# Expert regions zeroed at the start by 17 transfers, and nine expert tiles listed from three groups' counts

### What is the reference?

```python
h = tok_ref(...)                                  # embedding, conv, gate, layer norms
h = h + attn_ref(layernorm(h), Wq, Wk, Wv)        # thresholded attention
xf = layernorm(h)                                 # 2048 tokens x 128
logits = xf @ Wr + br                             # 16 experts
topk_w, topk_idx = top_k(softmax(logits), 2)
topk_w = topk_w / max(topk_w.sum(-1), 1e-9)
for e in range(16):                               # 128 -> 256 -> 128
    o = gelu(xf @ W1[e] + b1[e]) @ W2[e] + b2[e]
    y = y + combine[:, e:e+1] * o
out = h + (xf + y)
```

### What does the change do?

The zeros no longer follow the counts. VectorE writes a zero block of 17 rows a partition at the start, and SyncE then issues 16 transfers that fill whole regions (2176 rows of 528 bytes each) and one for the dummy rows, ahead of the loads of the expert weights. GpSimd waits for all of them before the first group's scatters. The table is made twice: after three groups' counts for the first nine full tiles (EARLY = 9), placed in VectorE's program ahead of the fourth group's choice, and after all counts for the other 23 and the tails. Loads of the nine wait for the scatters of three groups only; the others wait for the fourth group's too. The 24 constant matmuls are gone. The exponentials of the router's weights move behind the expert tiles, the sum of `h1` and the staged rows into expert steps 9 to 12, and the GELU table is loaded at the start.

```diff
+    EARLY_GROUPS = GROUPS - 1
+    EARLY = TOPK * EARLY_GROUPS * N // P - (EXPERTS - 1)
+    LATE = FULL - EARLY
+    X1 = EXPERTS + 1
...
-        def zero_fill(eng, e):
-
-            n = eng.value_load(count_i[0:1, e:e + 1], min_val=0, max_val=T)
-            eng.dma_start(slots[bass.ds(n + e * REGION, P), :], zero_rows[:]).then_inc(zeros_out, 16)
...
+            sp.wait_ge(zeros_ready, 2)
+            for e in range(EXPERTS):
+                sp.dma_start(slots[e * REGION:(e + 1) * REGION, :].rearrange("(p r) c -> p r c", p=P),
+                             zero_rows[:]).then_inc(zeros_out, 16)
+            sp.dma_start(slots[DUMMY:SLOTS, :], zero_rows[:, 0, :]).then_inc(zeros_out, 16)
...
-            sp.wait_ge(consts_ready, 2)
-            sp.dma_start(slots[DUMMY:DUMMY + P, :], zero_rows[:]).then_inc(dummy_out, 16)
-
-            sp.wait_ge(count_ready, 1)
-            for e in range(EXPERTS // 2):
-                zero_fill(sp, e)
-
 
             sp.wait_ge(table_ready, 1)
-            sp.wait_ge(dummy_out, 16)
+            sp.wait_ge(early_rows_out, 16 * TOPK * GS * EARLY_GROUPS)
             for j in range(TILES):
                 u = j % U
+                if j == EARLY:
+                    sp.wait_ge(table_ready, 2)
                 if j < FULL:
                     row = sp.value_load(tile_row[0:1, j:j + 1], min_val=0, max_val=DUMMY)
                 else:
                     row = sp.value_load(tail_row[0:1, j - FULL:j - FULL + 1], min_val=0, max_val=DUMMY - P)
-                if j == 0:
-                    sp.wait_ge(rows_out, 16 * TOPK * SEQS)
-                if j == FULL:
-                    sp.wait_ge(zeros_out, 16 * EXPERTS)
+                if j == EARLY:
+                    sp.wait_ge(late_rows_out, 16 * TOPK * GS * (GROUPS - EARLY_GROUPS))
                 if j >= U:
...
             def scatter_rows(s, g):
+                if g == 0:
+                    pool.wait_ge(zeros_out, 16 * (EXPERTS + 1))
                 pool.wait_ge(staged, g + 1)
                 pool.wait_ge(slots_ready, g + 1)
                 for k in range(TOPK):
                     pool.indirect_dma_start(
                         out=slots, out_offset=bass.IndirectOffsetOnAxis(
                             ap=slot_of[:, g, k, s:s + 1].bitcast(U32), axis=0),
-                        in_=stage[:, k, g, s, :], in_offset=None).then_inc(rows_out, 16)
+                        in_=stage[:, k, g, s, :], in_offset=None).then_inc(
+                            early_rows_out if g < EARLY_GROUPS else late_rows_out, 16)
...
+            act.wait_ge(consts_ready, 2)
+            act.activation(gelu_of_one[:], ones_row[:, 0:1], ACT.Gelu)
...
-            act.wait_ge(count_ready, 1)
-            for e in range(EXPERTS // 2, EXPERTS):
-                zero_fill(act, e)
-
-
-            act.wait_ge(shifted_ready, 1)
-            act.activation(exps[:], shifted[:], ACT.Exp)
-            act.activation(top_exps[:], top_shifted[:], ACT.Exp).then_inc(exp_ready, 1)
-            act.activation(gelu_of_one[:], ones_row[:, 0:1], ACT.Gelu)
...
+            act.wait_ge(shifted_ready, 1)
+            act.activation(exps[:], shifted[:], ACT.Exp)
+            act.activation(top_exps[:], top_shifted[:], ACT.Exp).then_inc(exp_ready, 1)
...
+            dve.memset(zero_rows[:, :, 0:D], 0.0).then_inc(zeros_ready, 1)
+            dve.memset(zero_rows[:, :, D:ROW].bitcast(I32), NOWHERE).then_inc(zeros_ready, 1)
...
+            def list_tiles(late):
+
+                at, tiles = (slice(EARLY, FULL), LATE) if late else (slice(0, EARLY), EARLY)
+                dve.wait_ge(count_psum, late + 1)
+                link(dve.tensor_copy(count_i[:, late, :], table_bank[late][:, 128:128 + EXPERTS]))
+                link(dve.tensor_scalar(tiles_i[:, late, :], count_i[:, late, :], P.bit_length() - 1, None,
+                                       ALU.logical_shift_right))
+                link(dve.tensor_copy(tiles_f[:, late, 0:EXPERTS], tiles_i[:, late, :]))
+                if late:
+                    dve.scalar_tensor_tensor(out=tail_row[:], in0=tiles_f[:, 1, 0:EXPERTS], scalar=float(P),
+                                             in1=region_at[:, 0:EXPERTS], op0=ALU.mult, op1=ALU.add)
+                    link(dve.tensor_tensor(left[:], tiles_f[:, 1, :], taken[:], ALU.subtract))
+                    link(dve.tensor_tensor_scan(upto[:, 1, :], left[:], zeros_e[:], 0.0, ALU.add, ALU.add))
+                else:
+                    link(dve.tensor_tensor_scan(upto[:, 0, :], tiles_f[:, 0, :], zeros_e[:], 0.0, ALU.add, ALU.add))
+                    link(dve.tensor_scalar(most[:], upto[:, 0, :], float(EARLY), None, ALU.min))
+                    dve.tensor_copy(taken[:, 0:1], most[:, 0:1])
+                    dve.tensor_tensor(taken[:, 1:X1], most[:, 1:X1], most[:, 0:EXPERTS], ALU.subtract)
+
+                every = [P, tiles, EXPERTS]
+                dve.tensor_tensor(done_before[:, at, :], tile_id[:, at].unsqueeze(2).broadcast_to(every),
+                                  upto[:, late, 0:EXPERTS].unsqueeze(1).broadcast_to(every), ALU.is_ge)
+                link(dve.tensor_tensor(behind_f[:, late, :], tiles_f[:, late, :], upto[:, late, :], ALU.subtract))
+                link(dve.scalar_tensor_tensor(out=begin_at[:, late, :], in0=behind_f[:, late, :], scalar=float(P),
+                                              in1=region_at[:], op0=ALU.mult, op1=ALU.add))
+                link(dve.tensor_tensor(skip_rows[:, late, :], begin_at[:, late, 1:X1], begin_at[:, late, 0:EXPERTS],
+                                       ALU.subtract))
+                dve.tensor_tensor(skipped[:, at, :], done_before[:, at, :],
+                                  skip_rows[:, late, :].unsqueeze(1).broadcast_to(every), ALU.mult)
+                link(dve.tensor_reduce(tile_expert[:, at], done_before[:, at, :], AX_X, ALU.add))
+                last = dve.tensor_scalar(tile_onehot[:, at], tile_expert[0:EXPERTS, at], part_id[0:EXPERTS, :], None,
+                                         ALU.is_equal)
+                if late:
+                    last = dve.tensor_copy(tile_onehot[:, FULL:], ident[0:EXPERTS, 0:EXPERTS])
+                last.then_inc(onehot_tile, 1)
+                link(dve.tensor_reduce(tile_skip[:, at], skipped[:, at, :], AX_X, ALU.add))
+                dve.tensor_scalar(tile_w[:, at], tile_expert[:, at], float(EXPERTS - 1), None, ALU.min)
+                link(dve.scalar_tensor_tensor(out=tile_row_f[:, at], in0=tile_id[:, at], scalar=float(P),
+                                              in1=tile_skip[:, at], op0=ALU.mult, op1=ALU.add))
+                dve.tensor_scalar(tile_row[:, at], tile_row_f[:, at], begin_at[:, late, 0:1], float(DUMMY), ALU.add,
+                                  ALU.min).then_inc(table_ready, 1)
+
+            def bias_table(late):
+
+                at = slice(EARLY, TILES) if late else slice(0, EARLY)
+                dve.wait_ge(b1_psum, late + 1)
+                dve.tensor_copy(tile_b1[:, :, at], table_bank[late][:, 256:256 + 2 * TILES].rearrange(
+                    "p (c j) -> p c j", c=2)[:, :, at]).then_inc(b1_ready, 1)
...
+            dve.wait_ge(w1_in, 16)
+            dve.wait_ge(table_ready, 1)
+            for j in range(WB):
+                load_expert(j)
+                copy_w1(j)
+            bias_table(0)
+            list_tiles(1)
+            bias_table(1)
             largest = top8[:, :, 0:1]
             dve.tensor_tensor(shifted[:], logits[:], largest.broadcast_to([P, GROUPS * GS, EXPERTS]), ALU.subtract)
             dve.tensor_tensor(top_shifted[:], top8[:, :, 0:TOPK], largest.broadcast_to([P, GROUPS * GS, TOPK]),
                               ALU.subtract).then_inc(shifted_ready, 1)
-
-
-            dve.wait_ge(h1_ready, GROUPS)
-            for g in range(GROUPS):
-                last = dve.tensor_tensor(by_seq(h0[:, g, :]), by_seq(h1[:, g, :]), stage[:, 0, g, :, 0:D], ALU.add)
-            link(last)
+            dve.wait_ge(fb_in, 32)
+
+            experts(load_expert=lookup, add_b2=add_b2, copy_w1=later, base=base)
...
-                if g == GROUPS - 1:
-                    pe.wait_ge(slots_ready, GROUPS)
-                    pe.matmul(bank[7][:, 128:128 + EXPERTS], ones_b[:], chosen_sum[:, GROUPS, :],
+                if g >= EARLY_GROUPS - 1:
+                    late = g - (EARLY_GROUPS - 1)
+                    pe.wait_ge(chosen_ready, 2 * g + 2)
+                    if late:
+                        pe.wait_ge(slots_ready, GROUPS)
+                    else:
+                        pe.wait_ge(a_ready, GROUPS)
+                    pe.matmul(table_bank[late][:, 128:128 + EXPERTS], ones_b[:], chosen_sum[:, g + 1, :],
                               start=True, stop=True).then_inc(count_psum, 1)
...
+            def bias_of(late):
+                at = slice(EARLY, TILES) if late else slice(0, EARLY)
+                pe.wait_ge(onehot_tile, late + 1)
+                for c in range(2):
```

(119 more changed lines are left out.)

### What did one profiled run look like?

How to read it: one execution, slowest core, us unless ns; L and a number is a source line. 1 busy time by engine, 2 the same in 40 slices (tenths; PEclk the granted TensorE clock), 3 DMA queues, 4 the chain that set the end, 5 groups by cost and what they waited for, 6 DMA issues and landing times.

```text
span 240.0 us, 3389 instructions
## 1 busy us (share of the span) xinstructions
PE 150.3 (63%) x769; PEld 104.5 (44%) x769; DVE 93.0 (39%) x376; ACT 85.1 (35%) x252; POOL 120.6 (50%) x183
## 2 busy tenths in 40 slices
PE   4769494998788504931529049778688597695000
PEld 1634243644534402620424038767576587584000
DVE  2501443459576850452384222323342212112065
ACT  2131445335745205202200314554365345353050
POOL 5200346254525787737767004465656666566160
PEclk9999998599997955575557858799999889799755
DMA  2798000000000110110132322333332232000385
GB/s 77 222 389 337 0 0 3 3 0 1 0 0 11 38 34 11 56 34 23 56 101 82 101 53 74 88 93 90 85 97 78 79 85 60 0 20 11 109 241 175
DMA packets 23179, 18.11 MB, mean 75 GB/s; under 512 B 3249, under 2 KB 20971, under 8 KB 23032
## 3 DMA queue, kind: packets, MB, share of 16 engines
q1 hardware_dynamic: 19448, 13.08, 18.5%
q0 software_dynamic: 2560, 4.27, 5.2%
q10 hardware_dynamic: 1152, 0.54, 0.8%
HBM read 11.42 MB, written 7.51 MB: 79 GB/s over the span
## 4 chain that ended last, share of the span: by engine, by line
issue 48%; PE 23%; SPq 13%; another core or an unknown queue 4%; DMA 4%; ACT 3%; DVE 2%; POOL 1%; DVEq 0%; ACTq 0%
PE bank L986 11%; PE bank L976 10%; SPq L302 4%; ACT act_hT L533 2%; SPq L282 2%; SPq L281 2%; DMA work_b<-parts 2%; PE bank L963 2%; DVE work_c L773 2%; POOL parts L430 1%; DMA parts<-work_a,xt 1%; SPq L301 1%; DMA xt<-slots 1%; SPq L335 1%
## 5 line engine op out<-in xcount | busy, mean ns | idle before, releaser
L430 POOL DMA_INDIRECT parts<-work_a,xt x48 | 47.2, 983 | 44.7 <-DVE work_a L756 35.0
L986 PE MATMUL bank<-w_sb,act_hT 128*128 (+1 forms) x192 | 35.1, 310 | 15.2 <-ACT act_hT L533 13.2
L533 ACT ACTIVATE act_hT<-bank,tile_b 128x128 f32<-128x128 f32 x96 | 30.2, 367 | 39.9 <-PE bank L976 25.5
L415 POOL DMA_INDIRECT slots<-stage,slot_of x32 | 32.1, 1004 | 14.5 <-issue 10.9
L986 PEld LDWEIGHTS bank<-w_sb,act_hT 128*128 128x128 f32 x192 | 27.9, 209 | 22.1 <-issue 17.6
L756 DVE TENSOR_TENSOR work_a<-bank,fb_bc 128x128 f32<-128x128 f32 x48 | 13.8, 291 | 56.1 <-PE bank L986 39.7
L848 PE MATMUL bank<-x1T,convw_sb 128*128 128x512 f32 x48 | 24.1, 653 | 1.8 <-ACT x1T L472 1.8
L247 POOL TENSOR_SCALAR rs_work<-mean_var 128x4 f32<-128x4 f32 x16 | 4.2, 261 | 37.2 <-DVE mean_var L583 36.7
L976 PE MATMUL bank<-xtT,tile_w 128*128 128x128 f32 x128 | 22.6, 306 | 0.3 <-issue 0.3
L976 PEld LDWEIGHTS bank<-xtT,tile_w 128*128 128x128 f32 x128 | 19.7, 220 | 0.6 <-issue 0.5
L963 PE MATMUL bank<-ident,xt 128*128 128x128 f32 x48 | 14.5, 302 | 8.3 <-DMA xt<-slots 8.3
(11 more groups left out here) (142 smaller groups left out, 232.1 us busy)
## 6 DMA issues: line engine op xcount, KB each, us to landing
xt<-slots SPq DMA_DIRECT2D x48, 66.0 KB
w_sb<-in_L_ffn_W_dram SPq DMA_DIRECT2D x1, 2048.0 KB, 9.0
fb_bc<-in_L_ffn_b_dram SPq DMA_DIRECT2D x1, 1024.0 KB, 5.3
work_b<-parts SPq DMA_DIRECT2D x4, 256.0 KB, 3.8
work_a<-parts SPq DMA_DIRECT2D x4, 256.0 KB, 5.3
out_dram<-work_c SPq DMA_DIRECT2D x4, 256.0 KB, 2.2
parts<-work_a,xt POOLq DMA_INDIRECT x48
slots<-zero_rows SPq DMA_DIRECT2D x9, 66.0 KB, 5.1
```

The costliest lines, as they stand in the source:

```text
L415: pool.indirect_dma_start(out=slots, out_offset=bass.IndirectOffsetOnAxis(ap=slot_of[:, g, k, s:s + 1].bitcast(U32), axis=0), in_=stage[:, ...
L430: pool.indirect_dma_start(out=parts, out_offset=bass.IndirectOffsetOnAxis(ap=xt[:, u, ROW_PLACE:ROW_PLACE + 1].bitcast(U32), axis=0), in_= ...
L533: last = act.activation(act_hT[:, b, c, :], bank[2 + b][:, c * P:(c + 1) * P], ACT.Gelu, bias=tile_b1[:, c, j:j + 1])
L986: last = pe.matmul(bank[5 + j % 2][:, 0:D], act_hT[:, b, c, :], flat(w2_sb[:, expert_of(j), c, :]), start=(c == 0), stop=(c == 1))
```

### How fast was the old version?

| | before |
|---|---|
| median of three runs | 243.28 us |
| the profiled execution: its time, its span | 241.76 us, 240.0 us |
| busy: TensorE, VectorE, ScalarE, GpSimd | 150.3, 93.0, 85.1, 120.6 us |
| moved by DMA over the span | 18.11 MB |
| chain that ended last: issue, PE, SyncE's queue | 48%, 23%, 13% |
| first and last scatter of result rows, start | 146.20 us, 222.41 us |

### Did it help?

The kernel now needs 3.5% less time.

The changed kernel took 234.07 us (median of ten runs, 232.08 to 235.98) against 242.52 us (240.11 to 244.1) of the kernel before beside it: ratio 0.9651, 95% interval 0.9595 to 0.9707, faster by 8.4 us. On another chip, in a later comparison, the ratio was 0.9754 (0.9687 to 0.982), 6 us.

What follows compares the result with a forecast made beforehand. SyncE's queue and the scatters were taken to bound the gap before the first tile, TensorE the 48 tiles after. 243.3 - 14 + 2 + 1 gave 232, better pacing 231 us; range 224 to 241.

Steps and rivals of the forecast that it cites:

- The earlier start: Between front and first expert tile: first load leaves near 124 instead of 138.34 us, so tiles start about 14 us earlier.
- What stands between start and first result: First expert tiles: nine tiles at 1.65 us cover 15 us; the only loss charged is perhaps 2 us for clock.
- 2 lost for the clock: TensorE at the first tiles: losing the constant matmuls, which raised the clock until 138 us, costs perhaps 2 us.
- 1 in the front: Start of the kernel: 1 us allowed for VectorE's fill of zeros and slower fetches.
- better pacing: Expert tiles: somewhat better pacing from the early start takes the sum from 232 to 231 us.
- The feared slower side: Front: zero writes at only 200 GB/s end near 100 us and hold GpSimd, about 258 us; slower given 0.11.
- The pace and the end: Expert tiles near 1.65 us each on TensorE, then 22 us of end part; moved exponentials hide behind scatters and reading.

### Why was the prediction right, and which term was off?

**The main cause of the 8.4 us.** Nine expert tiles start while the last group's rows are still being scattered: TensorE turns the first tile at 126.14 us instead of 140.32, and its first result leaves at 138.36 instead of 146.20. These 7.8 us stay to the end of the span (240.0 to 232.2). With the same kernel made to wait for all rows before the first load, zeros still at the start, the time was 0.9958 of the kernel before (0.991 to 1.0006); with the early start it was 0.9651 (0.9595 to 0.9707), and 0.9754 (0.9687 to 0.982) on another chip. So the early start carries all but about 1 us, and that 1 us is not clear of zero. An early start with the zeros left between the stages was not run.

**The earlier start, forecast at 14 us: right.** The first load left at 123.90 instead of 138.34 us, 14.4 us earlier. The last row scatter is not earlier (131.27 against 130.56), so this is the removed zero transfers and the early list together: made to wait for all rows, the kernel turned its first tile 4.2 us earlier than the kernel before, and the early list adds the other 10.0. The early table was made in VectorE's gap as forecast: written at 113.75, and the next group's choice began at 118.31 (117.39 before). The prediction allowed 2.5 us from the end of the third group's last scatter until its rows have landed, an estimate with no row behind it. Measured, that scatter ran from 120.47 to 121.43 and SyncE's wait for it was over at 122.78, 1.35 us after its end. It ran 0.9 us later than the prediction took it to, so the two errors nearly cancel, and the forecast of 124 for the first load owes part of its accuracy to that. The Trainium skill, page "DMA: Bandwidth & Descriptors", section "Anatomy of one DMA — SWDGE (gpsimd) path", gives about 2.0 us fixed for a transfer issued by GpSimd. The trace is near it: 2.3 us from the start of the scatter of 66 KB to the end of SyncE's wait.

**What stands between start and first result, forecast at about 2 us: this is the step that was mis-sized.** The sum was 14 us gained, 2 lost for the clock and 1 in the front, 11 in all, and 12 with an allowance for better pacing; measured were 8.4, and 5.7 on another chip. The prediction let nine tiles run at the later pace of 1.65 us each from the first load on and put nothing down for slow loads. Measured, 6.2 us of the 14.2 were lost before the first tile's second product. The prediction counted the 14.79 us in which the eight zero transfers held SyncE's queue as gone with them. But the time was mostly the price of that queue under GpSimd's scatters, up to 0.7 us a step: in the first 10 us only four transfers went out, and the other four followed 1.0 to 1.2 us apart behind the scatters. The early loads, moved into that stretch, pay it too; the third and fourth came about 4 us apart, where 1.1 us is the distance outside the scatters. Two runs show it. With the scatters held back, eight loads went out in 10 us instead of four. With the addresses read ahead of the wait, so that a load is three steps and not six, TensorE waited for no rows and the time fell from 0.9754 to 0.9605 of the kernel before on one chip, about 4 us.

That 231 came as near to 234.07 as it did is in part luck: the 2 us were charged to a cause that no run shows, and covered a third of a loss that the prediction didn't foresee.

**The constant matmuls.** No run shows the 2 us charged for them. In both kernels the first products run at half clock (1.20 and 1.19 us for four matmuls). Before, the clock rose during the 24 matmuls, at 128.9 us, and was at half again from 135.9, ahead of the first tile at 140.32, much as the prediction read from the slices. With ten put back into the changed kernel the clock stayed at half and the time at 0.9772 (0.97 to 0.9845), the same as without them on that chip; all 24 were not tried, nor was a full clock in this stretch.

**The front.** Forecast +1 us: GpSimd's first norm work stands at 10.26 instead of 9.50 us, behind VectorE's fill of the zero block, and the last row scatter is 0.7 us later. The 18 MB of zeros moved from 8.2 to 55.0 us, 46.8 us where the prediction had 47 and an end near 60, and the weights were done by 70 us, ahead of the first scatter at 76.84 us (75.91 before). The feared slower side, zeros at 200 GB/s that hold GpSimd, did not come.

**The pace and the end.** Forecast unchanged, and so it was: 76.3 us against 76.2 from first to last result, and 17.6 us from there to the end of the span in both, with the exponentials now behind the tiles. The small bonus "better pacing" did not come either.

**What stays open.** With the addresses read ahead, the first tile's second product came 4.9 us earlier than in the changed kernel beside it but the first result only 1.9 us, for a pause of ScalarE (4.6 us) and VectorE behind which the profile shows no clear releaser: it names a product of TensorE for ScalarE, but that was done near 131.6 us and ScalarE went on at 134.48. Pauses that it puts to an unknown releaser, up to 3.6 us each, stand in the profiles before and after alike (ScalarE in the tile stretch: 10.6 us before, 11.2 us after), and no run here took them away.

### What carries over to other kernels?

When work is moved into a stretch where another engine scatters, look first at how fast the queue that must feed it runs there: a row that says "8 transfers, 14.8 us" may be the price of the queue's steps and not of the bytes. Keep the steps between a wait and the first transfers few, by reading addresses into registers while the queue still waits. And compare the gain at several marks (first load, first tile, first result, last result): the mark where it shrinks names the stage to mend.

### What did the runs show of the hardware?

- With no scatter running, SyncE's queue issued a load with an address from memory each 1.1 us (nine in a row, one of them after 1.6 us, with the late scatters held back). While GpSimd issued one indirect scatter each 1.27 us, its instructions took up to 0.7 us each, register operations included, and a load up to 4.2 us. The queue's own transfers may be part of it: in the kernel with the addresses ahead, the nine address reads ran at 114.2 to 118.9 us, under scatters but with no load of the queue on its way, and 26 of their 27 steps had their usual length. One register operation, at 119.2 us, took 0.61 us all the same, so that both are needed is not shown; the number of scatters in a row may matter as well. In the tile stage of the changed kernel, under the result scatters, long steps come back between short ones (0.69 us at 148.0). ScalarE's queue had them too, in its eight zero transfers of the kernel before (up to 0.72 us).

```profile
L320 SPq TENSOR_LOAD <-tile_row x9: 261/268/472, 114.2 to 118.9; - x9
```

- Whether the descriptors, the transfers or the recording of them holds the queue was not tried. The Trainium skill, page "DMA: Bandwidth & Descriptors", section "Issuing engines are not separate DMA queues", says that starting transfers from several engines at once saves only the issuing time, usually small beside the transfer. Here the issuing time was the larger part: up to 4.2 us for a load whose packets moved in 0.7 us.
- Zero fills with 8,976 bytes in one run per partition went to DRAM while the page shows 408 to 425 GB/s, and the first scatter of rows came 0.9 us later than before.
